# Reordering the opening of a two-layer recurrent-attention and mixture-of-experts kernel

**Profiler page.** How to read it: one execution, slowest core, us unless ns; L and a number is a source line. 1 busy time by engine, 2 the same in 40 slices (tenths; PEclk the granted TensorE clock), 3 DMA queues, 4 the chain that set the end, 5 groups by cost and what they waited for, 6 DMA issues and landing times.

```text
span 386.3 us, 5219 instructions; the slowest of 8 cores (379.9 to 386.3 us)
## 1 busy us (share of the span) xinstructions
PE 364.7 (94%) x1725; PEld 300.0 (78%) x1725; DVE 255.2 (66%) x468; ACT 210.6 (55%) x386; POOL 207.5 (54%) x261
## 2 busy tenths in 40 slices
PE   7899898999899999999999999998999899999994
PEld 6787686787688787787787787786697688888882
DVE  4398776785676776785785785775568966454434
ACT  4448555664674665664664664652668545445432
POOL 2663449757549538639539539446013365545631
PEclk9699899999999999999999999999999999999999
DMA  5403415607804802703703704403002273655201
GB/s 158 110 1 126 104 40 149 165 0 197 249 5 92 249 1 76 237 2 91 224 0 107 207 1 114 160 1 125 0 2 81 55 262 136 193 176 154 77 2 54
DMA packets 17499, 40.39 MB, mean 105 GB/s; under 512 B 2528, under 2 KB 3264, under 8 KB 17472
## 3 DMA queue, kind: packets, MB, share of 16 engines
q1 hardware_dynamic: 17472, 40.05, 34.9%
HBM read 39.40 MB, written 0.64 MB: 104 GB/s over the span
## 4 chain that ended last, share of the span: by engine, by line
PE 51%; DVE 22%; ACT 15%; issue 4%; DMA 4%; POOL 2%; SPq 1%; DVEq 0%; POOLq 0%
PE ring_ps L133 11%; PE ring_ps L135 10%; PE ring_ps L134 10%; PE acc_ps L133 5%; PE acc_ps L135 4%; PE acc_ps L134 4%; ACT scratch L930 3%; DVE ring_ps L1303 2%; DVE one_ps L1314 2%; DMA scratch<-gates 2%; ACT scratch L947 2%; ACT scratch L951 2%; DVE h_lo L1354 2%; ACT ring_ps L965 2%; ACT y_hi L957 2%
## 5 line engine op out<-in xcount | busy, mean ns | idle before, releaser
L1557 POOL TENSOR_TENSOR w_lo<-w_raw,w_hi 128x512 fp32r<-128x512 f32 (+2 forms) x65 | 87.9, 1357 | 36.9 <-ACT w_hi L879 33.4
L133 PE MATMUL ring_ps<-xn_hi,w_hi 128*128 128x512 f32 (+1 forms) x208 | 82.1, 395 | 5.1 <-DVE h_lo L1354 4.8
L134 PE MATMUL ring_ps<-xn_lo,w_hi 128*128 128x512 f32 (+1 forms) x208 | 80.3, 386 | 0.0
L135 PE MATMUL ring_ps<-xn_hi,w_lo 128*128 128x512 f32 (+1 forms) x208 | 80.3, 386 | 0.0
L133 PEld LDWEIGHTS ring_ps<-xn_hi,w_hi 128*128 128x128 f32 x208 | 39.3, 189 | 15.3 <-DVE h_lo L1354 8.1
L940 ACT ACTIVATE a_hi<-ring_ps 128x512 fp32r<-128x512 f32 (+2 forms) x48 | 25.2, 525 | 44.4 <-DVE ring_ps L1303 44.3
L135 PEld LDWEIGHTS ring_ps<-xn_hi,w_lo 128*128 128x128 f32 x208 | 39.1, 188 | 8.3
L134 PEld LDWEIGHTS ring_ps<-xn_lo,w_hi 128*128 128x128 f32 x208 | 39.3, 189 | 6.5
L1640 POOL TENSOR_TENSOR scratch<-scratch 128x512 f32<-128x512 f32 x16 | 21.2, 1325 | 29.6 <-ACT scratch L971 29.6
L1303 DVE TENSOR_TENSOR ring_ps<-ring_ps,scratch 128x512 f32<-128x512 f32 (+2 forms) x48 | 27.5, 603 | 12.7 <-PE ring_ps L135 12.7
L1545 POOL CAST w_hi<-w_raw 128x512 fp32r<-128x512 f32 (+1 forms) x43 | 27.9, 650 | 10.6 <-DMA w_raw<-in_w_e 6.0
(11 more groups left out here) (253 smaller groups left out, 860.3 us busy)
## 6 DMA issues: line engine op xcount, KB each, us to landing
scratch<-gates SPq DMA_DIRECT2D x24, 512.0 KB, 4.8
w_raw<-in_w_e SPq DMA_DIRECT2D x34, 256.0 KB, 3.9
w_raw<-in_w_e SPq DMA_DIRECT2D x20, 384.0 KB, 3.1
w_raw<-in_w_qk SPq DMA_DIRECT2D x8, 384.0 KB, 4.4
wc_raw<-in_w_c SPq DMA_DIRECT2D x8, 256.0 KB, 3.8
scratch<-g_rows SPq DMA_DIRECT2D x7, 256.0 KB, 5.0
w_raw<-in_w_v SPq DMA_DIRECT2D x4, 256.0 KB, 4.1
w_raw<-in_w_mix SPq DMA_DIRECT2D x3, 256.0 KB, 3.9
```

Of the source, the lines that this page charges most:

```text
L133: pe.matmul(out, w_hi, x_hi, start=first, stop=False)
L134: pe.matmul(out, w_hi, x_lo, start=False, stop=False)
L135: return pe.matmul(out, w_lo, x_hi, start=False, stop=last)
L1557: ins = pool.tensor_tensor(w_lo[:, p % W_SLOTS, there], w_raw[:, p % RAW_SLOTS, there], w_hi[:, p % W_SLOTS, there].bitcast(F32), ALU.subt ...
```

**Timings so far.**

| | us |
|---|---|
| median of 3 executions | 387.36 (385.31 to 388.37) |
| profiled execution, its own time | 388.01 |
| its span, slowest core (core 4) | 386.3 |
| PE busy in the span | 364.7 (94%) |
| DVE busy | 255.2 (66%) |
| ACT busy | 210.6 (55%) |
| POOL busy | 207.5 (54%) |

**Computes.**

```python
xn = _layernorm(x, axis=-1)
s = _L0_attn_ref(xn, ...)       # power attention, degree 2, 8 kv heads x 2 query heads, D = 128
g = _silu(_L0_ffn_ref(xn, ...)) # 32 routed experts (top 6) and shared ones
x = x + s * g
...                             # second layer: gated linear mixer, 16 experts

# what the opening of the kernel computes, from _L0_attn_ref and _L0_ffn_ref
v = (hidden_states @ Wv).reshape(B, T, H, D)
g = hidden_states @ Wg
log_g = jax.nn.log_sigmoid(GATE_OFFSET + g.astype(jnp.float32))
logG = jnp.cumsum(log_g, axis=1)
a = ((q @ k.T) * scale) ** 2 * exp(logG[t] - logG[s])  # causal; written short here
s = jax.nn.sigmoid(xf @ Wr.T + br)                     # router, then top groups, top 6
```

**Modification.** The router's product goes ahead of the first V tile; a plain copy of the tokens, which it needs, is made ahead of their high half. The low halves of weight pieces 0 and 1 move from GpSimd to VectorE, between the tokens' low halves, and their high halves on ScalarE move behind the tokens' copies. The first V tile takes its products in another order. The series of the logarithm, 17 dependent steps behind the ratio, becomes two lanes of powers of the fourth order, with constants laid down in advance: 12 such steps. The decay sums and the turning of g go ahead of V's later tiles. Three groups of matmuls that only keep TensorE running (2, 3 and 6) are left out. On the DMA queue small tables go ahead of piece 2, and three expert pieces ahead of the wait for g.

```diff
-WARM_UP, WARM_TOKENS, WARM_VALUES, WARM_SUMS, WARM_SCORES, WARM_TURN, WARM_NORM = 13, 3, 2, 3, 6, 2, 14
+LOG_TERMS = 3
+WARM_UP, WARM_TOKENS, WARM_TURN, WARM_NORM = 13, 3, 2, 14
...
 def lo_on_vector(p):
-    return p >= PIECE["e1", 0] and p % 2 == 1
+    return p < KC or (p >= PIECE["e1", 0] and p % 2 == 1)
...
             load_w(0)
             load_w(1)
-            load_w(2)
             sp.dma_start(cols[:, :], a["cols"]).then_inc(cols_loaded, 16)
             sp.dma_start(br0[:, :], a["br0"].to_broadcast([P, E0])).then_inc(cols_loaded, 16)
+            load_w(2)
...
+            for p in range(len(OPENING) + 1, len(OPENING) + 1 + RAW_SLOTS):
+                load_w(p)
             sp.wait_ge(g_t_ready, 1)
             sp.dma_start(g_rows.rearrange("h (j t) -> (h j) t", t=P), g_t[0:small, :]).then_inc(g_stored, 16)
             sp.wait_ge(g_stored, 16)
-            for p in range(len(OPENING) + 1, len(OPENING) + 1 + RAW_SLOTS):
-                load_w(p)
...
             def first_values(bank, tok):
-                pe.wait_ge(xn_hi_ready, 1)
-                pe.wait_ge(w_hi_ready, KC)
+                pe.wait_ge(xn_ready, 1)
                 for k in range(KC):
+                    pe.wait_ge(w_hi_ready, k + 1)
                     pe.matmul(bank, xn_hi[:, k, tok], w(w_hi, "v", k, 0, VHALF), start=(k == 0), stop=False)
+                    pe.matmul(bank, xn_lo[:, k, tok], w(w_hi, "v", k, 0, VHALF), start=False, stop=False)
                 for k in range(KC):
                     wait_w(pe, "v", k)
-                    pe.matmul(bank, xn_hi[:, k, tok], w(w_lo, "v", k, 0, VHALF), start=False, stop=False)
-                pe.wait_ge(xn_ready, 1)
-                for k in range(KC):
-                    mm = pe.matmul(bank, xn_lo[:, k, tok], w(w_hi, "v", k, 0, VHALF), start=False, stop=(k == KC - 1))
+                    mm = pe.matmul(bank, xn_hi[:, k, tok], w(w_lo, "v", k, 0, VHALF), start=False, stop=(k == KC - 1))
                 return mm
...
             turn_tokens()
-            keep_warm(WARM_VALUES)
+            router(0, rw0, LOG0, range(TT))
             values(0, [0])
-            router(0, rw0, LOG0, range(TT))
             values(0, [1])
             project(0, 0)
             project(0, 1)
             values(0, [2])
             project(0, 2)
+            decay_sums()
             values(0, [3])
-            pe.wait_ge(log_out, 1)
-            keep_warm(WARM_SUMS)
-            decay_sums()
+            turn_g()
             values(1, [0])
-            turn_g()
...
                     values(1, [1])
-                    keep_warm_norm(WARM_SCORES)
...
             def tokens_high():
                 for n in range(HALVES):
                     act.wait_ge(tok_turned, (n + 1) * TT // 2)
+                    act.activation(xn[:, :, half(n)], turned(n), ACT.Copy).then_inc(normed, 1)
                     act.activation(xn_hi[:, :, half(n)], turned(n), ACT.Copy).then_inc(xn_hi_ready, 1)
-                for n in range(HALVES):
-                    act.wait_ge(xn_ready, n + 1)
-                    act.activation(xn[:, :, half(n)], turned(n), ACT.Copy).then_inc(normed, 1)
+                    split_hi(n)
...
             deviations()
-            split_hi(0)
-            split_hi(1)
             tokens_high()
             split_hi(2)
+            act.wait_ge(absz_ready, 1)
+            act.activation(u[:, :], absz[:, :], ACT.Exp, scale=-1.0).then_inc(u_ready, 1)
             v_high(0, [0])
             split_hi(3)
-            act.wait_ge(absz_ready, 1)
-            act.activation(u[:, :], absz[:, :], ACT.Exp, scale=-1.0).then_inc(u_ready, 1)
...
             v_high(0, [3])
+            decays(0)
             v_high(1, [0])
-            decays(0)
...
                     dve.tensor_tensor(xn_lo[:, :, half(n)], turned(n), xn_hi[:, :, half(n)].bitcast(F32),
                                       ALU.subtract).then_inc(xn_ready, 1)
+                    split_lo(n)
...
             norm_tokens()
-            v_low(0, [0])
             copy_logits(0, logits0, LOG0)
             log_gates_first()
             dve.wait_ge(cols_loaded, 32)
             route0_logits()
             log_gates_ratio()
+            v_low(0, [0])
+            route0_scores()
             v_low(0, [1])
-            route0_scores()
+            route0_groups()
             qk_low(0, 0)
-            route0_groups()
             qk_low(0, 1)
             v_low(0, [2])
             route0_pick()
             qk_low(0, 2)
+            sum_gates()
             v_low(0, [3])
-            sum_gates()
+            copy_g()
             route0_experts()
-            copy_g()
...
             def log_gates():
                 link = Chain(pool, log_steps)
+                pool.wait_ge(log_terms, 2 * LOG_TERMS + 1)
                 pool.wait_ge(absz_ready, 1)
                 link(pool.tensor_scalar(z[:, :], z[:, :], 0.0, None, ALU.min))
                 pool.wait_ge(ratio_ready, 1)
                 link(pool.tensor_tensor(q2[:, :], ratio[:, :], ratio[:, :], ALU.mult))
-                link(pool.tensor_scalar(poly[:, :], q2[:, :], -2.0 / 17.0, -2.0 / 15.0, ALU.mult, ALU.add))
-                for odd in (13, 11, 9, 7, 5, 3, 1):
-                    link(pool.tensor_tensor(poly[:, :], poly[:, :], q2[:, :], ALU.mult))
-                    link(pool.tensor_scalar(poly[:, :], poly[:, :], -2.0 / odd, None, ALU.add))
-                link(pool.tensor_tensor(poly[:, :], poly[:, :], ratio[:, :], ALU.mult))
-                pool.tensor_tensor(logg, poly[:, :], z[:, :], ALU.add).then_inc(logg_ready, 1)
+                link(pool.tensor_tensor(q4[:, :], q2[:, :], q2[:, :], ALU.mult))
+                link(pool.tensor_scalar(lanes[:, 0], q4[:, :], -2.0 / 17.0, -2.0 / 13.0, ALU.mult, ALU.add))
+                for n in range(LOG_TERMS):
+                    link(pool.tensor_tensor(lanes, lanes, q4.unsqueeze(1).to_broadcast([P, 2, small]), ALU.mult))
+                    link(pool.tensor_tensor(lanes, lanes, terms[:, n], ALU.add))
+                link(pool.tensor_tensor(lanes[:, 1], lanes[:, 1], q2[:, :], ALU.mult))
+                link(pool.tensor_tensor(lanes[:, 0], lanes[:, 0], lanes[:, 1], ALU.add))
+                link(pool.tensor_tensor(lanes[:, 0], lanes[:, 0], ratio[:, :], ALU.mult))
+                pool.tensor_tensor(logg, lanes[:, 0], z[:, :], ALU.add).then_inc(logg_ready, 1)
...
-            split_lo(0, VHALF // P)
-            split_lo(1, VHALF // P)
             split_lo(2)
-            split_lo(3)
             log_gates()
-            for p in range(4, BEGUN):
+            for p in range(3, BEGUN):
                 split_lo(p)
```

More of the change, by code:

```diff
@@ L277, in program @@
         g = area(AT_INV + 8 * small, P)
+        q4, lanes = poly, area(AT_INV + 8 * small + P, 2, small)
+        terms = scratch[:, AT_INV + 10 * small + P:AT_INV + (10 + 2 * LOG_TERMS) * small + P].rearrange(
+            "p (n l s) -> p n l s", n=LOG_TERMS, l=2)
         x_tok, norm_tok = area(LN_XC, TT, D), area(LN_SQ, TT, D)
@@ L344, in program @@
         g_loaded = sem("g_loaded")
-        low_added, low_summed = sems("low_added low_summed")
+        low_added, low_summed, log_terms = sems("low_added low_summed log_terms")
         (decay_raw, decay_ready, qk_proj, qk_hi_ready, qk_ready, scored, decayed, squared, a_ready,
@@ L1655, in _ @@
             pool.memset(g, 0.0).then_inc(g_filled, 1)
-            split_lo(0, VHALF // P)
-            split_lo(1, VHALF // P)
+            pool.memset(lanes[:, 1], -2.0 / 15.0).then_inc(log_terms, 1)
+            for n in range(LOG_TERMS):
+                for lane in range(2):
+                    pool.memset(terms[:, n, lane], -2.0 / (9 - 4 * n + 2 * lane)).then_inc(log_terms, 1)
             split_lo(2)
-            split_lo(3)
             log_gates()
-            for p in range(4, BEGUN):
+            for p in range(3, BEGUN):
                 split_lo(p)
```

**Outcome.** The kernel now needs 0.84% more time.

The changed kernel takes 390.25 us (median of 7 runs, 388.73 to 390.61), the kernel before beside it 386.7 us (median of 7, 385.31 to 388.41). The ratio is 1.0084, 95% interval 1.0062 to 1.0106: slower by 0.8%, where 383.2 us had been forecast. Some executions of most kernels fall into a slower state (about 400 us and more); the medians in us count them and the ratios leave them out, so kernels are compared here by their ratios.

A forecast was written before the change was run, and what follows sets the result against it. The prediction took a chain across engines to bound the opening, with VectorE the near bound from the logits' copy on. Its gains summed as 4.4 - 1.0 + 0.5 + 0.3, about 4.2 us, giving 383.2 us, range 380.2 to 386.6 us.

The forecast's parts named there:

- The router moved ahead: Opening: with the router first, its tokens are ready near 10 us and VectorE copies the logits at about 12 us.
- 4.4 us earlier: Opening: VectorE's copy of the logits shifts from 16.46 us to about 12 us, the forecast's largest term.
- VectorE is the near bound behind the logits: Opening, from the logits' copy at 16.46 us: VectorE is busy 8.44 us of 10.80 and 5.72 of 6.00.
- Waits for TensorE and a dip of its clock: Opening: part of the gain goes into waits for TensorE, whose clock dips again; minus 1 us.
- The warm matmuls left out: Opening: these matmuls, 1.50 us in one group, stood where VectorE was the bound; removal gives up to 0.5 us.
- Shorter series and earlier decay sums: Opening: the shorter series and earlier decay sums lie beside VectorE's work and give at most 0.5 us.
- The rival of 389 us: Before head 0 is done: TensorE idles, clock falls to 0.50, work takes some 6 us longer; 389 us, no chance given.
- What is won or lost in the opening is carried to the end: After the opening: TensorE is nearly always busy, so the gain of about 4.2 us lasts to the end, 383.2 us.

**Why the prediction was wrong.**

The main cause of the slowdown is TensorE's clock. The change makes TensorE wait 2.3 and 4.2 us for VectorE in the opening, where no wait had been over 1.1 us on the same core; behind both waits the granted clock was 0.50 on all eight cores, for 3.4 to 6.9 us each. The end of the opening is read here from VectorE's copy of the turned gates of the router. With matmuls of no use put into the waits, and nothing moved, the clock stayed at 1.00, that copy came back from 44.8 to 40.7 us, and the kernel took 387.35 us: ratio 1.0014 to the kernel before (0.9985 to 1.0043), against 1.0084 (1.0062 to 1.0106) for the change. On one core read through, 4.3 of 4.4 us were matmuls that ran at half clock.

The clock explains why the kernel is slower than before, and not alone why it isn't faster. In medians over the cores, the stretch from the copy of the logits to the copy of the gates took 25.5 us before, 28.7 us with the waits filled and 32.6 us in the changed kernel. So a head start of 2.3 us was won, 3.2 us went into a longer chain at full clock, and 3.9 us into the low clock: 4.8 us later in all.

The long waits come from the new order and from the loads. With the three early loads put back alone the ratio was 0.9983 (0.9947 to 1.0019), though six cores still fell to 0.50 at least once. With three places of the old order back (these loads behind the store of g, the low half of head 0's first projection ahead of the router's groups, the turning of g behind V's fifth tile) it was 0.9968 (0.9938 to 0.9998) on another chip.

Point by point:

- **The router moved ahead brings VectorE's copy of the logits to about 12 us.** Right: 12.2 us, although the first V tile ended at 13.4 us on core 5 and not near 12.5.
- **That is 4.4 us earlier.** Mis-sized: 2.3 us, from 14.5 us in the median of the cores. The row of 16.46 us was that of core 4, the slowest, which had the clock at 0.50 from 12.6 to 19.4 us and a router of 3.27 us. Core 2 had 1.88 us and copied its logits at 14.56 us. The windows from 12.6 to 16.2 us of both cores show it (PEclk is the third number from the end):

```profile
core 2: us, PE busy (x) PEld busy (x) DVE busy (x) ACT busy (x) POOL busy (x), PEclk, DMA share, GB/s
12.60:16.20 3.60, 3.60 (x25) 3.27 (x25) 2.26 (x5) 1.28 (x5) 3.16 (x3) 1.00 0.42 88
...
core 4: us, PE busy (x) PEld busy (x) DVE busy (x) ACT busy (x) POOL busy (x), PEclk, DMA share, GB/s
12.60:16.20 3.60, 3.60 (x18) 3.51 (x17) 0.69 (x1) 1.11 (x2) 2.88 (x2) 0.50 0.58 135
```

- **VectorE is the near bound behind the logits, so a copy that is earlier ends the opening earlier.** This is the step that failed. The first half holds: VectorE's operations between the logits and the gates add up to 25.6 us on core 2 of the kernel before, in a stretch of 25.4 us (they overlap a little). The second half doesn't, even at full clock: in the run with the waits filled that stretch took 28.7 us on core 2. The operations add up to 26.9 us there, and VectorE's waits for other engines to 2.4 us where they had been 0.7. What grew lies early: the first low half of V, ahead of the logits before, is now behind them (0.7 us), the first step on the gates takes 1.64 us instead of 0.87 beside GpSimd's split of the Q and K weights, the group mask 0.87 instead of 0.20 us beside the next splits, and the product on the scores 1.77 instead of 0.29 us. So the low halves of a (the squared scores with their decay), for which TensorE waits ahead of the third scores, began at 34.0 us with the waits filled and at 36.3 us in the changed kernel, against 30.8 us before, although the logits had been copied 2.3 to 2.5 us earlier.
- **Waits for TensorE and a dip of its clock cost 1 us.** The mechanism was named, but no row stood behind the 1 us, and its size was missed by a factor of four: the gates came 4.1 us earlier with the waits filled. TensorE reached its places ahead of VectorE's results sooner and became the engine that waits, 2.3 and 4.2 us in one piece each.
- **The warm matmuls left out stood where VectorE was the bound, and give up to 0.5 us (0.3 in the sum).** No run shows such a gain. They stood where TensorE would otherwise idle, and without them the wait ahead of the third scores is 1.5 us longer. With that group put back alone the kernel took 389.34 us, ratio 1.0051 (1.0020 to 1.0083): lower than the change by the middle value, with intervals that overlap. The other two groups were not put back by themselves. With three places of the old order back and no such matmul added the ratio was 0.9968, so the loss can be had back without them.
- **Shorter series and earlier decay sums give at most 0.5 us.** The series was done at 20.3 us instead of 23.5 on core 2, and TensorE did not wait for it, but no run takes this apart, so what it gave is not known. What went unpriced was the loads moved ahead, two pieces of expert weights and one of Q and K weights. GpSimd then splits these three from 31 to 38 us on core 2, where it had been idle until 32.7 us, beside the routing steps ahead of the low halves that TensorE waits for, and one product of 0.29 us took 1.76 us. With these loads put back alone the wait fell from 4.2 to 1.7 us and the kernel took 386.86 us (ratio 0.9983).
- **The rival of 389 us: without the removed matmuls TensorE idles behind VectorE and its clock falls to 0.50 once more.** It named the outcome, but the range ended at 386.6 us and left it out, and it was tied to the removed matmuls alone. The wait of 2.3 us fell to 0.4 us with one VectorE step put back, and the wait of 4.2 us to 1.7 us with the loads put back, so the order and the loads made most of both (though with that step put back a wait of 2.4 us came up 3 us further on).
- **What is won or lost in the opening is carried to the end.** Right: the median core was 4.8 us later at the gates and still 4.8 us later at the last head. The kernel's time rose by 3.5 us only, as it is set by the slowest core, and three cores had a low stretch before as well: at the last head the slowest core came at 263.8 us before and at 265.4 us after.

The Trainium skill, page "TensorE: Matmul & The Clock Gate", section "HAM oscillation — how this bites in real kernels", describes a kernel whose matmuls start at half clock again after every wait for a DMA. This case's traces agree for waits on VectorE (0.50 behind both waits). They add that the same wait of 2.3 us dropped the clock on four of eight cores in the run with the loads put back and on all eight in the changed kernel.

How far the collisions of VectorE and GpSimd cost time beside the clock isn't settled: with the waits filled and the loads put back the ratio was 0.9971 (0.9944 to 0.9998), against 1.0014 (0.9985 to 1.0043) with the waits filled alone, on two chips. In the traces, the two cores that stayed at 1.00 with the loads put back alone took 27.8 and 28.3 us from the logits to the gates, against 28.7 us with the waits filled alone: 0.4 to 0.9 us, from one execution each.

**What to carry to other kernels.**

Before work is reordered, ask of each engine that gets faster what it will now wait for, and whether that wait comes in one piece: a wait of 2.3 us and one of 4.2 us ahead of dense matmuls cost here some 2 us more each, because what followed ran at half clock. Matmuls that only keep TensorE running stand where it would idle, so they can't be judged by "this engine isn't the bound here": ask how long the wait is without them. And a load that lands earlier starts work elsewhere that may collide with the chain.

Compare the granted clock of all cores before the rows of the slowest one are taken as those of the kernel: here the page's core was the only one with its clock down in the stretch that the forecast rested on.

**What the runs showed of the hardware.**

- The clock's fall is not a property of the program alone. With the three loads put back all eight cores had the same wait of 2.2 to 2.3 us ahead of head 0's third projection. Cores 0, 1, 5 and 7 kept 1.00 behind it, and four fell to 0.50, core 2 from 21.5 to 28.3 us.
- A product of 128 x 128 elements on VectorE took six times its time (1.76 against 0.29 us) and ended as GpSimd's subtraction of 1.80 us beside it ended. The Trainium skill, page "SBUF — State Buffer", section "Who interferes with whom", says that a VectorE instruction with two inputs in SBUF contends with a GpSimd instruction that reads SBUF, over a shared pair of ports that one holds alone. The trace agrees, the product starting 0.19 us behind the subtraction and ending 0.15 us behind it.
- On the second chip, in the run with the waits filled and the loads back, whole dies stood at a third level, 0.81: die 0 from about 19 to 34 us and again from 309 to 325 us, die 1 from 19 to 22 us. The Trainium skill, page "TensorE: Matmul & The Clock Gate", section "Seeing it yourself", names a peak-current limiter that takes a die to 13/16 of the clock. The level agrees; no run here shows the cause. With the three places of the old order back, on the same chip, only cores 2 and 3 of die 0 were at 0.81 in the opening, so there it was not the whole die.
